# Slot lookups of a GNN layer spread over the whole edge stage, with a lead that falls from five quads to one

## The chip, the cores and the metric

The kernel runs on one core of one Trainium2 chip. The metric is the device time of one execution in microseconds (us), the median of the runs shown.

## The reference

One pre-norm layer of a graph network over 100000 atoms of 256 features and 25000 edges, sorted by `src`:

```python
h = maximum(layernorm(x), 0)                       # 100000 x 256
p = h @ W_in2f
W = (ssp(edge_attr @ Wf1 + bf1) @ Wf2 + bf2) * edge_weight     # ssp(v) = softplus(v) - log 2
m = segment_sum(p[dst] * W, src, num_segments=100000)
m = ssp(m @ Wo1 + bo1) @ Wo2 + bo2
out = x + (h + m)
```

## The kernel before, in words

The 25000 edges are padded to 49 quads (`QUADS`) of 512 edges, 4 tiles (`JT`) of 128 edges each, 196 tiles in all (`TILES`). The 100000 atoms are streamed in 98 groups of 1024 rows, two groups for each quad. There are three stages.

**Setup.** VectorE and TensorE count which atoms occur as `src`, and a table in DRAM (`slot_table`) is made that gives each such atom a compact slot number. `look_idx` holds the place in the table for every edge.

**Edge stage**, a loop over the 49 quads on every engine. The stream part loads `xs` (SyncE), takes statistics (`stream_stats`, L759), normalizes on ScalarE (`norm_stream`, L444), adds a constant row (`add_lone`, L599) and adds and stores (`combine`, L933; SyncE). The edge part gathers the rows of `x` for a quad, projects them, computes the filter, multiplies the two to `msg`, and merges edges of the same atom within a tile pair into `row_now` (`keep_rows` on ScalarE, L463). VectorE's `find_rows(q)` (L909 to L918) then waits for the lookups of quad q and writes `add_idx`, the rows of the DRAM array `segment_sums` to which the quad's messages go. VectorE is in order: in the loop, `find_rows(q - 1)` stands behind `soft_max(q)` and `norm_1(q + 1)` and ahead of `norm_2(q + 1)` and the last two `combine` of quad q.

GpSimd's queue (POOL) holds only indirect DMAs in this stage. There are four kinds of 128 rows each: `gather` (L357, rows of x into `xg`), `look` (L364, one slot number per edge out of the table into `look_now`), `add_rows` (L374, accumulate `row_now` into `segment_sums`), and in the last stage L403. Ahead of the loop POOL issues the gathers of 14 quads and the lookups of 5 (`AHEAD`). Step q of its loop has two halves, w = 0 and 1. A half is a pair of accumulates of quad q, then up to two gathers, then up to two lookups. The first pair of a step waits for `add_idx` of the quad; each pair waits for its rows and until the pair before it has landed (`added`), since two accumulates may hit the same row. The gathers are spread over steps 0 to 43 (`GATHER_QUADS` = 44), 3 or 4 in a step. The lookups of quad q + 5 are issued in step q, four in each of steps 0 to 43. So steps 44 to 48 hold accumulates alone. `look_now` has 8 buffers (`LN`), `row_now` and `add_idx` have 4 (`RN`).

**Last stage.** When all accumulates have landed (`sp.wait_ge(added, 16 * TILES)`), the summed rows are loaded again in 49 quads, go through the output layers and are accumulated into the output (L403).

Of the kernel before, what the change touches and what calls it, by code (L numbers as in the profile page):

```python
# [9 lines left out]
JT = 4  # L10
QE = JT * P
QUADS = -(-EDGES // QE)
TILES = QUADS * JT
# [18 lines left out]
XS, HS, XG, RN, EN = 4, 2, 14, 4, 2  # L32
GATHER_QUADS = QUADS - 5
AHEAD, LN = 5, 8
ONE_HOTS = 4
SETUP_AT = 120
LOG2 = math.log(2.0)
# [6 lines left out]
def build(nc, x, src_cols, dst_cols, attr_t, weight_cols, w_in, wf1, bf1, wf2, bf2, wo1, bo1, wo2, bo2, out):  # L44
# [3 lines left out]
    with ctx:  # L48
        def sb(name, shape, dt=f32):
            return ctx.enter_context(nc.sbuf_tensor(name, shape, dt))  # L50
# [75 lines left out]
        iota_h = sb("iota_h", [P, HIGH], f16)  # L126
        low_hot = sb("low_hot", [P, ONE_HOTS, LOW], f16)
        high_hot = sb("high_hot", [P, ONE_HOTS, HIGH], f16)
        taken = sb("taken", [P, LC, HIGH], f16)
# [111 lines left out]
        def flat(t):  # L241
            return t.rearrange("p a b -> p (a b)")
# [78 lines left out]
        @block.gpsimd  # L321
        def _(pool):
            pool.memset(all_ones[:, :], 1.0).then_inc(const_step, 1)
            pool.memset(ident[:, :], 0.0).then_inc(const_step, 1)
            pool.memset(mask[:, :, :], 1.0).then_inc(const_step, 1)
            pool.memset(ones_h[:, :], 1.0).then_inc(const_step, 1)
            pool.memset(below[:, :], 1.0).then_inc(const_step, 1)
            pool.memset(before[:, :, :], 1.0).then_inc(const_step, 1)
            pool.iota(iota_i[:, :], [[1, HIGH]], base=0, channel_multiplier=0).then_inc(iota_made, 1)
            pool.iota(sum_trash_i[:, :], [[P, JT]], base=SUM_TRASH, channel_multiplier=1).then_inc(iota_made, 1)  # L330
            pool.iota(flat(out_trash_i[:, :, :]), [[P, 2 * JT]], base=OUT_TRASH, channel_multiplier=1).then_inc(iota_made, 1)
            pool.wait_ge(const_step, 6)
            pool.affine_select(out=ident[:, :], in_=ident[:, :], compare_op=ALU.not_equal, fill=1.0, base=0,
                               pattern=[[-1, P]], channel_multiplier=1).then_inc(const_made, 1)
            pool.affine_select(out=mask[:, 1], in_=mask[:, 1], compare_op=ALU.is_ge, fill=0.0, base=0,
                               pattern=[[-1, P]], channel_multiplier=1).then_inc(const_made, 1)
            pool.affine_select(out=below[:, :], in_=below[:, :], compare_op=ALU.is_gt, fill=0.0, base=0,
                               pattern=[[1, P]], channel_multiplier=-1).then_inc(const_made, 1)
            for m in range(4):
                pool.affine_select(out=before[:, m], in_=before[:, m], compare_op=ALU.is_gt, fill=0.0, base=-m * HC,  # L340
                                   pattern=[[1, HIGH]], channel_multiplier=-1).then_inc(const_made, 1)

            def at(idx):
                return bass.IndirectOffsetOnAxis(ap=idx, axis=0)

            def wait_alone(sem, value):
                pool.wait_ge(sem, value)
                pool.sem_inc(pool_waits, 1)

            def gathers_by(q):  # L350
                return XG * JT + (TILES - XG * JT) * min(q, GATHER_QUADS) // GATHER_QUADS

            def gather(t):
                q, j = t // JT, t % JT
                if q >= XG and j == 0:
                    wait_alone(edges_normed, q - XG + 1)
                pool.indirect_dma_start(xg[:, q % XG, j], None, x[:, :], at(dst_i[:, t:t + 1])  # L357
                                        ).then_inc(gathered[q % XG], 16)

            def look(t):  # L360
                q, j = t // JT, t % JT
                if q >= LN and j == 0:
                    wait_alone(add_idx_made, q - LN + 1)
                pool.indirect_dma_start(look_now[:, q % LN, j:j + 1], None, table[:, :], at(look_idx[:, t:t + 1])  # L364
                                        ).then_inc(looked[q % LN], 16)

            def add_rows(q, w):
                if w == 0:
                    wait_alone(add_idx_made, q + 1)
                wait_alone(rows_ready, 2 * q + w + 1)  # L370
                if 2 * q + w > 0:
                    wait_alone(added, (2 * q + w) * 32)
                for j in (2 * w, 2 * w + 1):
                    pool.indirect_dma_start(sums[:, :], at(add_idx[:, q % RN, j:j + 1]), row_now[:, q % RN, j], None,  # L374
                                            compute_op=ALU.add).then_inc(added, 16)

            pool.wait_ge(weights_in[1], 16)
            for t in range(XG * JT):
                gather(t)
            pool.wait_ge(keys_made, 1)  # L380
            pool.wait_ge(table_stored, 16)
            for t in range(AHEAD * JT):
                look(t)
            pool.wait_ge(sums_zeroed, 16 * ZERO_STEPS)
            for q in range(QUADS):
                gathers = range(gathers_by(q), gathers_by(q + 1))
                for w in range(2):
                    add_rows(q, w)
                    for t in gathers[2 * w:2 * w + 2]:
                        gather(t)  # L390
                    if q + AHEAD < QUADS:
                        look((q + AHEAD) * JT + 2 * w)
                        look((q + AHEAD) * JT + 2 * w + 1)

            for h in range(HS):
                pool.wait_ge(out_stored[h], 16 * (GROUPS // HS))
            pool.wait_ge(trash_zeroed, 16)
            for q in range(QUADS):
                wait_alone(f_rows, q + 1)
                if q >= 2:  # L400
                    wait_alone(out_added[(q - 2) % 4], 64 * ((q - 2) // 4 + 1))
                for j in range(JT):
                    pool.indirect_dma_start(out[:, :], at(out_idx[:, q % 4, j:j + 1]), f_out_rows[:, q % 4, j], None,  # L403
                                            compute_op=ALU.add).then_inc(out_added[q % 4], 16)
            for s in range(4):
                pool.wait_ge(out_added[s], 64 * ((QUADS - 1 - s) // 4 + 1))
# [138 lines left out]
        def _(pe):  # L545
# [8 lines left out]
            def count(t):  # L554
                pe.wait_ge(hots_made, t + 1)
                for k in range(LC):
                    ins = pe.matmul(ps_a[:, k, 0:HIGH], low_hot[:, t % ONE_HOTS, bass.ts(k, P)],  # L557
                                    high_hot[:, t % ONE_HOTS], start=(t == 0), stop=(t == TILES - 1))
                ins.then_inc(hots_counted, 1)
# [174 lines left out]
        def _(dve):  # L734
# [74 lines left out]
            def one_hots(t):  # L809
                if t >= ONE_HOTS:  # L810
                    dve.wait_ge(hots_counted, t - ONE_HOTS + 1)
                dve.tensor_scalar(low_hot[:, t % ONE_HOTS], iota_h[:, 0:LOW], low_f[:, t:t + 1], None, ALU.is_equal)  # L812
                dve.tensor_scalar(high_hot[:, t % ONE_HOTS], iota_h[:, :], high_f[:, t:t + 1], None, ALU.is_equal  # L813
                                  ).then_inc(hots_made, 1)
# [269 lines left out]
```

## Time and profile before

| | |
|---|---|
| median of 3 runs | 1415.18 us (1409.41 to 1415.19) |
| the profiled execution | 1419.41 us, its span 1417.6 us |
| setup, to about 152 us of the span | table and one-hot counts |
| edge stage, about 152 to 1003 us | 49 quads |
| last stage, about 1003 to 1418 us | 49 quads |
| busy over the span | PE 86%, DVE 80%, ACT 66%, POOL 73% |

The times in rows are microseconds from the first instruction of the profiled execution. PE is TensorE, DVE VectorE, ACT ScalarE, POOL GpSimd. A POOL row for an indirect DMA shows the time of its issue, not of its transfer.

### The profile page before, as it was taken

What the parts mean: (1) busy time and instruction counts of PE and PEld (TensorE: products, weight loads), DVE (VectorE), ACT (ScalarE), POOL (GpSimd) and SP (SyncE); (2) the same over time, 40 slices, a digit from 0 to 9 for tenths busy, and PEclk for the clock granted to TensorE, in tenths of its full rate; (3) what the DMA queues carried; (4) which work ended last, traced back from release to release, by engine and by line L of the source; (5) the groups of instructions that cost most, each with busy time, mean ns of one, the idle gap of its engine ahead of it and who ended that gap; (6) DMA issues with size and microseconds to landing.
All of it is one profiled execution on the core that took longest, in us unless ns stands there. A gap on an engine that the chain in (4) does not pass through costs nothing.

```text
span 1417.6 us, 19088 instructions
## 1 busy us (share of the span) xinstructions
PE 1212.3 (86%) x5554; PEld 831.5 (59%) x5619; DVE 1129.3 (80%) x3428; ACT 942.7 (66%) x1865; POOL 1033.5 (73%) x804
## 2 busy tenths in 40 slices
PE   7868888888888888888888888885599999999993
PEld 2224666666666666666666666663366767676672
DVE  7998999999999999999999999993145455454542
ACT  0004999989999999999899999994243434344340
POOL 7713577877787777887778877854178888888886
PEclk9988999999999999999999999998699999999997
DMA  9997899999999999999999999995478777777775
GB/s 309 368 352 232 283 307 304 307 294 310 304 296 307 303 298 299 312 309 307 297 305 303 313 307 308 306 271 112 107 124 142 132 143 131 145 135 138 142 103 56
DMA packets 168873, 348.04 MB, mean 246 GB/s; under 512 B 20960, under 2 KB 105920, under 8 KB 168768
## 3 DMA queue, kind: packets, MB, share of 16 engines
q1 hardware_dynamic: 96640, 268.78, 55.2%
q0 software_dynamic: 72128, 78.02, 34.0%
q8 instruction: 45, 0.74, 0.2%
q14 instruction: 60, 0.49, 0.1%
HBM read 163.21 MB, written 183.53 MB: 245 GB/s over the span
## 4 chain that ended last, share of the span: by engine, by line
POOL 32%; DVE 29%; issue 20%; DMA 12%; PE 3%; ACT 2%; SPq 0%; POOLq 0%; DVEq 0%; ACTq 0%
POOL out_rows L403 19%; DMA segment_sums<-row_now,add_idx 8%; DVE stats L759 7%; DVE hs L933 6%; POOL segment_sums L374 5%; POOL look_now L364 4%; DMA xs<-in_x 4%; POOL xg L357 4%; DVE high_hot L813 3%; DVE low_hot L812 2%; DVE stats L766 2%; DVE soft L943 2%; DVE msg L925 2%; DVE equal L902 1%; DVE soft L938 1%
## 5 line engine op out<-in xcount | busy, mean ns | idle before, releaser
L444 ACT ACTIVATE ps_u<-xs,shift,rstd 128x256 f32<-128x256 f32 x784 | 406.2, 564 | 72.6 <-PE ps_u L594 47.3
L374 POOL DMA_INDIRECT segment_sums<-row_now,add_idx x196 | 314.6, 1605 | 116.6 <-issue 55.8
L403 POOL DMA_INDIRECT out_rows<-xg,out_idx x196 | 315.7, 1611 | 92.7 <-issue 64.3
L759 DVE BATCH_NORM_STATS2 stats<-xs 128x6 f32<-128x256 f32 x784 | 269.5, 413 | 7.5 <-DMA xs<-in_x 7.1
L364 POOL DMA_INDIRECT look_now<-slot_table,look_idx x196 | 192.7, 983 | 106.0 <-issue 52.1
L933 DVE TENSOR_TENSOR hs<-ps_u,xs 128x512 f32<-128x512 f32 x392 | 259.0, 682 | 9.4 <-PE ps_u L599 9.3
L357 POOL DMA_INDIRECT xg<-in_x,dst_i x196 | 204.7, 1044 | 59.6 <-issue 58.4
L1012 DVE TENSOR_SCALAR xs<-xs 128x1024 f32<-128x1024 f32 x49 | 35.9, 732 | 198.3 <-ACT xs L523 198.3
L627 PE MATMUL ps_f<-wf_s,soft 128*128 128x256 f32 x784 | 182.3, 386 | 0.0
L717 PE MATMUL ps_u<-wo_s,xs 128*128 128x256 f32 x784 | 179.1, 382 | 2.4 <-DVE xg L1029 2.4
L607 PE MATMUL ps_h<-w_in_s,h_t 128*128 128x256 f32 x784 | 179.9, 383 | 0.0
L599 PE MATMUL ps_u<-lone_parts,all_ones 128*128 128x512 bf16 x328 | 121.2, 386 | 51.6 <-ACT ps_u L444 48.7
L607 PEld LDWEIGHTS ps_h<-w_in_s,h_t 128*128 128x128 f32 x784 | 151.5, 193 | 19.9
L627 PEld LDWEIGHTS ps_f<-wf_s,soft 128*128 128x128 f32 x784 | 144.9, 190 | 28.8 <-issue 11.1
L717 PEld LDWEIGHTS ps_u<-wo_s,xs 128*128 128x128 f32 x784 | 146.4, 192 | 21.4 <-issue 3.2
L599 PEld LDWEIGHTS ps_u<-lone_parts,all_ones 128*128 128x128 bf16 x392 | 38.1, 97 | 134.9 <-ACT ps_u L444 126.7
L523 ACT ACTIVATE xs<-ps_a,bo_c 128x512 f32<-128x512 f32 x50 | 31.6, 684 | 114.8 <-PE ps_a L706 114.8
L523 ACT ACTIVATE xs<-ps_h,bo_c 128x512 f32<-128x512 f32 x48 | 30.4, 684 | 108.1 <-PE ps_h L706 108.1
L428 ACT ACTIVATE h_rows<-xg,shift,rstd 128x256 f32<-128x256 f32 x196 | 101.9, 606 | 0.0
L557 PE MATMUL ps_a<-high_hot,low_hot 128*128 128x392 f16 x392 | 86.7, 344 | 15.2 <-DVE high_hot L813 15.2
L706 PE MATMUL ps_a<-hs,wo_s 128*128 128x512 f32 x200 | 92.4, 606 | 1.2 <-ACT hs L515 1.2
L659 PE MATMUL ps_f<-msg,equal 128*128 128x256 f32 x196 | 61.9, 397 | 32.1 <-DVE msg L925 27.4
(131 smaller groups left out, 1948.4 us busy)
## 6 DMA issues: line engine op xcount, KB each, us to landing
xs<-in_x SPq DMA_DIRECT2D x98, 1024.0 KB
out_rows<-hs SPq DMA_DIRECT2D x98, 1024.0 KB
segment_sums<-zeros SPq DMA_DIRECT2D x5, 5280.0 KB, 43.7
row_now<-segment_sums SPq DMA_DIRECT2D x49, 528.0 KB, 3.9
attr<-in_attr_t SPq DMA_DIRECT2D x49, 128.0 KB
xg<-in_x,dst_i POOLq DMA_INDIRECT x196, 5.8
look_now<-slot_table,look_idx POOLq DMA_INDIRECT x196
segment_sums<-row_now,add_idx POOLq DMA_INDIRECT x196
```

The lines of the kernel that those rows point to most:

```text
L357: pool.indirect_dma_start(xg[:, q % XG, j], None, x[:, :], at(dst_i[:, t:t + 1])).then_inc(gathered[q % XG], 16)
L364: pool.indirect_dma_start(look_now[:, q % LN, j:j + 1], None, table[:, :], at(look_idx[:, t:t + 1])).then_inc(looked[q % LN], 16)
L374: pool.indirect_dma_start(sums[:, :], at(add_idx[:, q % RN, j:j + 1]), row_now[:, q % RN, j], None, compute_op=ALU.add).then_inc(added, 16)
L403: pool.indirect_dma_start(out[:, :], at(out_idx[:, q % 4, j:j + 1]), f_out_rows[:, q % 4, j], None, compute_op=ALU.add).then_inc(out_added ...
L428: ins = act.activation(h_rows[:, j], xg[:, q % XG, j], ACT.Relu, bias=shift[:, q % 2, c:c + 1], scale=rstd[:, q % 2, c:c + 1])
L444: ins = act.activation(ps_u[:, k, bass.ts(i, F)], xs[:, g % XS, a], ACT.Relu, bias=shift[:, q % 2, c:c + 1], scale=rstd[:, q % 2, c:c + 1])
L599: pe.matmul(ps_u[:, n % KC], all_ones[:, :], flat(lone_parts[:, :, :]), start=False, stop=True, skip_group_check=True).then_inc(lone_added, 1)
L607: ins = pe.matmul(rows[:, j], h_t[:, k, bass.ts(j, P)], w_in_s[:, k], start=(k == 0), stop=(k == KC - 1))
L627: ins = pe.matmul(ps_f[:, w, bass.ts(j % 2, F)], soft[:, k, bass.ts(j, P)], wf2_s[:, k], start=False, stop=(j % 2 == 1 and k == KC - 1))
L717: ins = pe.matmul(rows[:, j], f_soft_rows[:, q % 2, k, bass.ts(j, P)], wo2_s[:, k], start=(k == 0), stop=(k == KC - 1))
L759: ins = dve.bn_stats(stats[:, q % 2, h * GA + a], xs[:, g % XS, a])
L933: dve.tensor_tensor(flat(hs[:, g % HS, a:a + 2]), ps_u[:, n % KC], flat(xs[:, g % XS, a:a + 2]), ALU.add).then_inc(part_summed, 1)
```

## The change

POOL still issues five quads of lookups ahead of the loop. The other 176 are spread evenly over steps 0 to 47, 3 or 4 in a step (3.67 on average), where they were four in each of steps 0 to 43. Lookup t stands in step q when `looks_by(q) <= t < looks_by(q + 1)`. The lead of the lookups over the accumulates so falls from five quads in step 0 to one in step 47. Within a step the first two go to the half w = 0 and the rest, one or two, to the half w = 1. Nothing else is changed: no instruction is added or removed, and all buffers are the same.

```diff
 GATHER_QUADS = QUADS - 5
 AHEAD, LN = 5, 8
+LOOK_QUADS = QUADS - 1
...
+            def looks_by(q):
+                return AHEAD * JT + (TILES - AHEAD * JT) * min(q, LOOK_QUADS) // LOOK_QUADS
+
...
             for q in range(QUADS):
                 gathers = range(gathers_by(q), gathers_by(q + 1))
+                looks = range(looks_by(q), looks_by(q + 1))
                 for w in range(2):
                     add_rows(q, w)
                     for t in gathers[2 * w:2 * w + 2]:
                         gather(t)
-                    if q + AHEAD < QUADS:
-                        look((q + AHEAD) * JT + 2 * w)
-                        look((q + AHEAD) * JT + 2 * w + 1)
+                    for t in looks[2 * w:2 * w + 2]:
+                        look(t)
```

## Rows read from the trace of the kernel before

**Rows 1.** Windows: edge stage full, its tail, last stage; busy us, clock, DMA share, GB/s.

```profile
140.00:935.00 795.00, 680.39 (x3333) 498.13 (x3393) 781.24 (x2385) 732.56 (x1512) 615.19 (x503) 1.00 1.00 303
935.00:1003.00 68.00, 37.58 (x185) 27.93 (x186) 32.47 (x98) 35.92 (x74) 29.79 (x20) 0.84 0.63 146
1003.00:1418.00 415.00, 386.30 (x1568) 266.69 (x1568) 190.98 (x441) 157.00 (x245) 315.75 (x196) 0.96 0.72 127
```

**Rows 2.** Timeline of DVE: find_rows of quads 22, 43, 44 to 48 (start, duration).

```profile
538.33 0.16 DVE L918 TENSOR_TENSOR add_idx<-look_now,spare 128x4 int32<-128x4 int32 x1
...
901.68 0.16 DVE L918 TENSOR_TENSOR add_idx<-look_now,spare 128x4 int32<-128x4 int32 x1
...
918.84 0.16 DVE L918 TENSOR_TENSOR add_idx<-look_now,spare 128x4 int32<-128x4 int32 x1
...
936.00 0.16 DVE L918 TENSOR_TENSOR add_idx<-look_now,spare 128x4 int32<-128x4 int32 x1
...
953.10 0.16 DVE L918 TENSOR_TENSOR add_idx<-look_now,spare 128x4 int32<-128x4 int32 x1
...
968.11 0.16 DVE L918 TENSOR_TENSOR add_idx<-look_now,spare 128x4 int32<-128x4 int32 x1
...
975.62 0.16 DVE L918 TENSOR_TENSOR add_idx<-look_now,spare 128x4 int32<-128x4 int32 x1
```

**Rows 3.** Timeline of POOL: step 22 begins at 553.00, its second half at 561.94.

```profile
553.00 1.62 POOL L374 DMA_INDIRECT segment_sums<-row_now,add_idx  x1 [0.30 <-issue]
554.93 1.60 POOL L374 DMA_INDIRECT segment_sums<-row_now,add_idx  x1 [0.30 <-issue]
556.83 1.02 POOL L357 DMA_INDIRECT xg<-in_x,dst_i  x1 [0.30 <-issue]
558.16 0.98 POOL L357 DMA_INDIRECT xg<-in_x,dst_i  x1 [0.30 <-issue]
559.44 0.94 POOL L364 DMA_INDIRECT look_now<-slot_table,look_idx  x1 [0.30 <-issue]
560.69 0.94 POOL L364 DMA_INDIRECT look_now<-slot_table,look_idx  x1 [0.30 <-issue]
561.94 1.62 POOL L374 DMA_INDIRECT segment_sums<-row_now,add_idx  x1 [0.30 <-ACT h_rows L428]
```

**Rows 4.** Timeline of POOL: steps 43 and 44 begin at 915.16 and 933.57.

```profile
915.16 1.62 POOL L374 DMA_INDIRECT segment_sums<-row_now,add_idx  x1 [0.30 <-issue]
...
924.10 1.62 POOL L374 DMA_INDIRECT segment_sums<-row_now,add_idx  x1 [0.30 <-issue]
...
933.57 1.62 POOL L374 DMA_INDIRECT segment_sums<-row_now,add_idx  x1 [0.30 <-issue]
935.50 1.60 POOL L374 DMA_INDIRECT segment_sums<-row_now,add_idx  x1 [0.30 <-issue]
```

**Rows 5.** Timeline of POOL: second half of step 44 to the last pair.

```profile
941.20 1.57 POOL L374 DMA_INDIRECT segment_sums<-row_now,add_idx  x1 [4.10 <-DMA segment_sums<-row_now,add_idx]
943.07 1.55 POOL L374 DMA_INDIRECT segment_sums<-row_now,add_idx  x1 [0.30 <-issue]
...
971.67 1.55 POOL L374 DMA_INDIRECT segment_sums<-row_now,add_idx  x1 [0.30 <-issue]
977.80 1.55 POOL L374 DMA_INDIRECT segment_sums<-row_now,add_idx  x1 [4.58 <-DMA segment_sums<-row_now,add_idx]
...
997.19 1.55 POOL L374 DMA_INDIRECT segment_sums<-row_now,add_idx  x1 [3.06 <-DMA segment_sums<-row_now,add_idx]
```

**Rows 6.** Chain of waits in order of time: start, us, what; around the stage's end.

```profile
971.67 5.20 DMA segment_sums<-row_now,add_idx
...
992.58 3.85 DMA segment_sums<-row_now,add_idx
...
999.05 3.84 DMA segment_sums<-row_now,add_idx
1002.91 3.85 DMA row_now<-segment_sums
```

**Rows 7.** Gathers from issue to landing: whole run; then the median within 880 to 930.

```profile
DMA to landing us min/median/max: 2.9/5.8/9.6
...
xg<-in_x,dst_i POOLq DMA_INDIRECT x10, 5.2
```

**Rows 8.** The same for the gathers issued within 560 to 930.

```profile
DMA to landing us min/median/max: 2.9/4.1/9.6
```

**Rows 9.** Timeline of POOL: second half of step 19.

```profile
508.06 1.62 POOL L374 DMA_INDIRECT segment_sums<-row_now,add_idx  x1 [3.37 <-DMA segment_sums<-row_now,add_idx]
```

## Prediction

> **What bounds the kernel now.** I first cut the span into windows. In the full edge stage DVE is busy 781 of 795 us, the DMA engines are full and POOL issues for 615 us. In the tail from 935 to 1003 us every engine is half idle, and then comes a last stage of 415 us that the change doesn't touch [rows 1]. So only the end of the edge stage matters, and with it the moment at which the last accumulate lands.
>
> Then I looked at two engines' timelines side by side. DVE's `find_rows` gives the pace of the edge stage: 538.33 for quad 22 and 918.84 for quad 44 are (918.84 - 538.33) / 22 = 17.30 us a quad [rows 2]. POOL takes the same time. Step 22 starts at 553.00 and step 43 at 915.16, (915.16 - 553.00) / 21 = 17.25 us a step, and in step 22 each gap between its instructions is 0.30 us: it issues without a break [rows 3, 4]. It runs behind: `add_idx` of quad 22 is ready at 538.49 and POOL uses it at 553.00, 14.5 us later; for quad 43 the lag is 915.16 - 901.84 = 13.3 us [rows 2 to 4]. DVE doesn't care, as its lookups were issued five quads ago and `row_now` has four buffers.
>
> The chain of waits then says what ends the stage. From 935.50 on it is made of accumulates alone: second accumulate of a pair, its landing, the next pair. The start of a second accumulate to the start of the next pair takes 5.70 us (935.50 to 941.20), 6.13 us at its longest (971.67 to 977.80), and 992.58 to 997.19, 4.61 us, when the stream is over [rows 4 to 6]. There are ten pairs in steps 44 to 48, and the last lands at 1002.9. DVE had the last `add_idx` at 975.8 [rows 2, 6]. POOL's lag is thus on the path, by 27 us at the end.
>
> **The change, part by part.**
>
> *Fewer lookups in steps 0 to 43.* They hold 161 instead of 176. One costs 1.25 us (559.44 to 560.69) [rows 3], so 15 x 1.25 = 19 us less POOL work, 0.42 us a step. The lag of 14.5 us at quad 22 would become 14.5 - 22 x 0.42 = 5.3 us, and over the next 21 steps POOL needs 16.83 us where DVE needs 17.30, so that the lag would be gone. Against that, some second halves now hold one gather and one lookup: 1.90 + 1.32 + 1.25 = 4.5 us between the second accumulate's start and the next pair, less than the 4.6 to 6.1 us that a pair needs to land [rows 3, 5, 6]. That costs up to 1.6 us in at most a third of the steps, some 0.3 us a step. What is left of the gain, 0.15 us a step, brings the lag at step 43 to about 2 us. The bounds are about 0.3 us, POOL's gap between two instructions [rows 3], and 5 us.
>
> *Lookups in steps 44 to 47.* Two of them after a pair take 2.5 us, and the pair must wait 4.6 to 6.1 us from its second start in any case, of which 1.9 us are its own issue [rows 5, 6]. So they cost POOL nothing: 2.5 is less than 2.7. The cover goes only where a pair lands within 4.4 us, which the tail never shows.
>
> *The lead.* This is the part with a price. Lookups count from 0, four to a quad. From `looks_by`, the last lookup of quads 38 to 43 stands in the first half of the step before the quad, and that of quads 44 to 48 in the second half of the step before. `find_rows(q)` needs it landed, and behind `find_rows` in DVE's queue stand the rest of the normalization and two `combine`, for which ScalarE, the stream's stores and then TensorE wait. A lookup's landing shows in no row, as nobody waits for one. The nearest rows are gathers, the same kind of DMA with 1 KB instead of 4 bytes a row: 2.9 us at least, 4.1 us as the median of 560 to 930 and 5.2 us just ahead of the tail, 9.6 us at most [rows 7, 8]. I take 5.2 for quad 44 and 4.1 for the tail, where traffic is lighter; 2.9 and 5.8 are the bounds.
>
> *The sum, as one chain.* With a lag of 2 us, step 43 starts at 901.84 + 2 = 903.8 and its second half 8.94 us later [rows 4], at 912.8. The pair (3.83) and two gathers (2.61) later, at 919.2, the last lookup of quad 44 is issued; it lands at 924.4. DVE was there at 918.84: it **waits 5.6 us**, and all that follows on DVE moves by that. In quads 38 to 43 the lookup is issued within 3.83 + 2.61 + 1.25 = 7.7 us of the step's start and lands after 12.9 us plus the lag, ahead of 17.1 us, so there is no wait while the lag is under 4.2 us.
> Step 44 starts at 925.0, its second half at 925.0 + 1.9 + 5.5 = 932.4 (5.5 is the mean of the six gaps from 935.50 to 977.80: 42.3 us less five times the 1.87 us within a pair, over 6 [rows 4, 5]). Its first lookup after the pair completes quad 45: 936.2 + 5.2 = 941.4, against 936.00 + 5.6 = 941.6 on DVE. Quad 46 comes likewise just in time: 953.3 + 5.2 = 958.5 against 953.10 + 5.6 = 958.7.
> Step 46 starts at 959.1, its second half at 966.5; the last lookup of quad 47 is issued at 971.6 and lands at 975.7. DVE would be there at 968.11 + 5.6 = 973.7: it waits 2 us more. In step 47, from 976.2, the second half comes at 976.2 + 1.9 + 5.0 = 983.1, the last lookup of quad 48 at 988.2, landed at 992.3. DVE would have been ready some 10 us before. The last step starts at 992.8, its second pair at 992.8 + 1.9 + 4.6 = 999.3, that pair's second accumulate at 1001.2, and it lands 3.85 us later at 1005.0 [rows 2, 5, 6].
> Before it was 1002.9, so **2.1 us are lost**: POOL makes good about 12 us of lag, and the lookup's trip in front of quads 44, 47 and 48 takes it back. The span of 1417.6 becomes 1419.7 us. The profiled execution took 1419.41 us, 4.2 above the median of the runs; the difference of 2.1 carried to the median 1415.18 gives **1417.3 us**.
>
> By the Trainium skill (DMA: Bandwidth & Descriptors, Anatomy of one DMA) a DMA issued by GpSimd takes about 2.0 us plus its bytes at 436 GB/s. For the accumulates that is 2.3 us where rows show 3.85 to 5.2 [rows 6], so here the rule is too fast by 1.5 us or more; for a lookup it would be 2.0 us, which no row here shows.
>
> **The rivals.**
>
> *Quick lookups.* If a lookup lands in the least that a gather took, 2.9 us, quad 44 stalls for 3.3 us only, the last lookup of quad 47 isn't waited for by more than 1 us, and that of quad 48 lands at 987.7. Then the pairs follow at 988.2 and 994.7 and the end is 1000.4, 2.5 us earlier than before: 1412.7 us. For it: few bytes. Against it: the lookup is issued right behind accumulates and gathers in the same queue. With the skill's 2.0 us (same page and section) the chain would end at 997.8 and give 1410.1 us, an estimate.
>
> *The lookups off the path.* Were quads 47 and 48 bound by rows alone, the pairs would start at 969.1, 976.0, 982.4 and 988.9 and land at 994.6: 8.3 us gained, 1406.9 us. But the last lookup can't be issued before 976.0 + 5.1 = 981.1 and would have to land within a microsecond. Only a change of the pace of the whole stage could bring as much.
>
> *Lookups and accumulates behind one another, slower than before.* All go through one software queue. In steps 43 to 47 each pair may land as late as the slowest of the tail, 6.13 us to the next start, and each lookup at 5.8 us, the median of all gathers [rows 5, 7], while the lag at step 43 is 4 us. Quad 44 then stalls for 8.3 us. Step 46 starts at 961.9 and its last lookup lands at 980.8; step 47 starts at 981.3, the last lookup lands at 1000.2, the last two pairs start at 1000.7 and 1008.7, and with 5.2 us to land the end is 1015.8: 12.9 us lost, 1428.1 us. It decides from a landing of about 5.5 us with gaps of 5.8 us. The same cause works earlier: with over 4.2 us of lag DVE stalls from quad 38 on. For it: in the stage just ahead of the tail DMA queues are full, and before step 22 POOL once waited 3.37 us for a pair although two gathers and two lookups stood behind it [rows 9]. Against it: from 977.80 on gaps are 4.6 us.
>
> That the change doesn't do what it says is excluded: the order of POOL's queue is written out.
>
> **How the numbers follow.** 0.5% is 7.1 us, about what a measurement of this kernel can tell from no change. Chances: forecast 0.50, quick lookups 0.20, lookups off the path 0.06, slower 0.24. The first two lie within 0.5%, so faster 0.06, same 0.70, slower 0.24. The range goes from 1409, the quick case less the spread of the runs before, to 1427, most of the way to the slow case.
>
> **What would show it.** DVE's `find_rows` (L918 before) shows idle time in front of it that ends with the lookups' DMA: about 5 us at quad 44, 2 at quad 47, and over 10 at quad 48. POOL's lag is about 2 us at step 43 instead of 13.3. In steps 44 to 47 two lookups stand behind each pair, and waits for the pair's landing are shorter by as much. The last accumulate lands near 1005, and the last stage takes 415 us as before. Wrong would be: DVE stalling in front of `find_rows` at quads below 44, or a last step that starts before 985.

## The result: slower, and in two groups

The changed kernel takes **1457.55 us** in the median of 5 runs (1429.29 to 1459.62), against 1415.18 us (1409.41 to 1417.65, 5 runs) before. Its executions fall into two groups. Of the 12 taken in all (these and the run called again, below), six lie from 1453.38 to 1459.62 us, five from 1423.80 to 1429.29, and one at 1440.93. The ratio to before, 1.0149 with a 95% interval of 1.0079 to 1.0220, is formed from the two quickest of the first five alone (1429.29 and 1440.93 us); the slower group would be at 1.03. The groups are part of the effect, as the experiments show. The profile is of the slower group (1457.55 us, span 1455.7 us). The quicker one was never caught in a profile.

The windows of the changed kernel, with the columns of [rows 1] (length; busy us of PE, its weight loads, DVE, ACT and POOL; granted clock, DMA share, GB/s):

```profile
140.00:735.00 595.00, 518.89 (x2555) 373.99 (x2553) 587.82 (x1789) 551.44 (x1139) 454.24 (x371) 1.00 1.00 305
...
810.00:960.00 150.00, 110.54 (x469) 80.97 (x469) 107.04 (x332) 101.70 (x210) 91.29 (x76) 0.84 0.77 226
960.00:1044.00 84.00, 52.33 (x233) 39.34 (x232) 44.83 (x129) 46.74 (x95) 44.52 (x34) 0.80 0.62 154
1044.00:1456.00 412.00, 385.52 (x1568) 266.39 (x1568) 191.14 (x441) 157.13 (x245) 315.84 (x196) 0.97 0.73 127
```

A new stretch stands in the middle of the edge stage. From 810 to 960 us DVE is busy 107 of 150 us, where it was busy 588 of 595 us up to 735. Moved data fall from 305 to 226 GB/s. The granted clock of TensorE, 1.00 (its full level, 2.4 GHz) up to 735 us, is 0.84 in the mean here, with TensorE busy 110.54 of 150 us. The lower clock isn't what stops DVE: in this window DVE waited 2.2 us for TensorE and 40.4 us for lookups. DVE's waits over the whole span name the cause; a wait for lookups did not exist before:

```profile
DVE add_idx L922 <- DMA look_now<-slot_table,look_idx: 57.2, 10, 12.9
```

The timeline of DVE shows `find_rows` (L922 now) for quads 0, 37, 38, 39, 44, 45 and 48, with the wait ahead of it in brackets:

```profile
153.68 0.16 DVE L922 TENSOR_TENSOR add_idx<-look_now,spare 128x4 int32<-128x4 int32 x1
...
791.49 0.16 DVE L922 TENSOR_TENSOR add_idx<-look_now,spare 128x4 int32<-128x4 int32 x1
...
815.27 0.16 DVE L922 TENSOR_TENSOR add_idx<-look_now,spare 128x4 int32<-128x4 int32 x1 [5.14 <-DMA look_now<-slot_table,look_idx]
...
836.62 0.18 DVE L922 TENSOR_TENSOR add_idx<-look_now,spare 128x4 int32<-128x4 int32 x1 [3.92 <-DMA look_now<-slot_table,look_idx]
...
956.11 0.16 DVE L922 TENSOR_TENSOR add_idx<-look_now,spare 128x4 int32<-128x4 int32 x1 [12.86 <-DMA look_now<-slot_table,look_idx]
...
977.64 0.16 DVE L922 TENSOR_TENSOR add_idx<-look_now,spare 128x4 int32<-128x4 int32 x1 [4.14 <-DMA look_now<-slot_table,look_idx]
...
1028.89 0.16 DVE L922 TENSOR_TENSOR add_idx<-look_now,spare 128x4 int32<-128x4 int32 x1 [10.79 <-DMA look_now<-slot_table,look_idx]
```

The same of the kernel before, for quads 0 and 37, which the rows above the prediction don't hold:

```profile
155.75 0.16 DVE L918 TENSOR_TENSOR add_idx<-look_now,spare 128x4 int32<-128x4 int32 x1
...
798.55 0.16 DVE L918 TENSOR_TENSOR add_idx<-look_now,spare 128x4 int32<-128x4 int32 x1
```

These rows locate the 38.1 us by which the span grew (1455.7 against 1417.6). Setup is 2.1 us shorter. Quads 0 to 37 take 637.8 us instead of 642.8, 5.0 less. From quad 37 to quad 44 it is 956.11 - 791.49 = 164.6 us instead of 918.84 - 798.55 = 120.3 [rows 2]: **44.3 us lost in seven quads**. From there to the last landing, at 1042.2, it is 86.1 instead of 84.1 us, and the last stage takes 1.2 us less. The sum is 38.0.

In those seven quads POOL doesn't work more, it waits. First its timeline from the second half of step 37 to the start of step 38, then three pieces of the chain of waits. Each piece runs from the issue of the second accumulate of a pair to the landing of the pair:

```profile
814.59 1.62 POOL L378 DMA_INDIRECT segment_sums<-row_now,add_idx  x1 [0.97 <-DMA segment_sums<-row_now,add_idx]
816.51 1.60 POOL L378 DMA_INDIRECT segment_sums<-row_now,add_idx  x1 [0.30 <-issue]
818.41 1.02 POOL L358 DMA_INDIRECT xg<-in_x,dst_i  x1 [0.30 <-issue]
819.74 0.98 POOL L368 DMA_INDIRECT look_now<-slot_table,look_idx  x1 [0.30 <-issue]
821.02 0.94 POOL L368 DMA_INDIRECT look_now<-slot_table,look_idx  x1 [0.30 <-issue]
827.54 1.62 POOL L378 DMA_INDIRECT segment_sums<-row_now,add_idx  x1 [5.58 <-DMA segment_sums<-row_now,add_idx]
```

```profile
816.51 10.23 DMA segment_sums<-row_now,add_idx
...
838.53 8.32 DMA segment_sums<-row_now,add_idx
849.85 8.44 DMA segment_sums<-row_now,add_idx
```

A pair that landed in 3.85 to 5.2 us [rows 6] takes 8.3 to 10.2 us in these pieces, and 6.87 to 10.25 us in all nine that the chain has from 816 to 940 us. The timeline of SyncE's queue tells what else starts then:

```profile
838.21 0.38 SPq L306 DMA_DIRECT2D out_rows<-hs  x1
838.64 0.50 SPq L261 DMA_DIRECT2D xs<-in_x  x1
847.48 0.38 SPq L306 DMA_DIRECT2D out_rows<-hs  x1
847.91 0.47 SPq L261 DMA_DIRECT2D xs<-in_x  x1
```

`find_rows` of quad 39 was let go at 836.62 by a lookup of POOL's step 38. Behind it in DVE's queue stand the last two `combine` of a group (836.82 and 837.50). They end at 838.2, and SyncE at once starts the 1 MB store and the 1 MB load of the next group. POOL, which had issued that lookup in the first half of its step, is just then at the second pair: 838.53, landed 8.32 us later.

### The profile page after: what moved, and what is told of

It reads as the page before. It is cut to its first block, busy times and chain, and to the rows that moved or that the text cites. A ratio compares the mean times of both kernels' runs of the same rounds, so it can differ in the third digit from the quotient of the medians.

```text
span 1455.7 us, 19153 instructions
## 1 busy us (share of the span) xinstructions
PE 1239.9 (85%) x5619; PEld 848.6 (58%) x5619; DVE 1129.2 (78%) x3428; ACT 943.9 (65%) x1865; POOL 1040.7 (71%) x804
## 4 chain that ended last, share of the span: by engine, by line
DVE 40%; POOL 23%; DMA 18%; issue 14%; PE 3%; ACT 2%; SPq 0%; POOLq 0%; DVEq 0%; ACTq 0%
POOL out_rows L407 18%; DVE stats L763 10%; DMA segment_sums<-row_now,add_idx 10%; DVE hs L937 9%; DMA xs<-in_x 6%; DVE high_hot L817 3%; POOL segment_sums L378 3%; DVE soft L947 3%; DVE stats L770 3%; DVE low_hot L816 2%; DVE msg L929 2%; DVE equal L906 2%; DVE soft L942 1%; DMA look_now<-slot_table,look_idx 1%; POOL xg L358 1%
## 5 line engine op out<-in xcount | busy, mean ns | idle before, releaser
L937 DVE TENSOR_TENSOR hs<-ps_u,xs 128x512 f32<-128x512 f32 x392 | 259.8, 682 | 10.4 <-PE ps_u L603 10.2
L358 POOL DMA_INDIRECT xg<-in_x,dst_i x196 | 214.8, 1096 | 59.6 <-issue 55.9
L368 POOL DMA_INDIRECT look_now<-slot_table,look_idx x196 | 188.9, 964 | 95.0 <-issue 54.5
L603 PE MATMUL ps_u<-lone_parts,all_ones 128*128 128x512 bf16 x392 | 150.2, 400 | 98.5 <-ACT ps_u L448 96.0
L710 PE MATMUL ps_h<-hs,wo_s 128*128 128x512 f32 x192 | 86.4, 593 | 1.5 <-ACT hs L519 1.5
```

Source lines behind the costliest of these rows:

```text
L603: pe.matmul(ps_u[:, n % KC], all_ones[:, :], flat(lone_parts[:, :, :]), start=False, stop=True, skip_group_check=True).then_inc(lone_added, 1)
L710: ins = pe.matmul((ps_a, ps_h)[q % 2][:, c], wo1_s[:, k, bass.ts(c, P)], f_sums_t[:, q % 2, k], start=(k == 0), stop=(k == KC - 1))
L937: dve.tensor_tensor(flat(hs[:, g % HS, a:a + 2]), ps_u[:, n % KC], flat(xs[:, g % XS, a:a + 2]), ALU.add).then_inc(part_summed, 1)
```

## Theory and rivals

By lag I mean, as in the prediction, the time from the end of `find_rows` of a quad to the start of POOL's step for it. The theory: POOL's lag behind DVE has two regimes, of 4 to 5 us and of 12 to 14 us. From quad 38 on the changed kernel ties DVE to the first half of POOL's step q - 1. With the small lag that costs a microsecond or two a quad. With the large one DVE stalls in each quad, and the stall makes the stream's transfers start together with POOL's pairs, so that these land late and the lag never shrinks. The rivals: a disturbance from outside makes the slower executions; lookups between accumulates slow these down by themselves; the order in POOL's queue is at fault.

## First experiments: the same again, a longer lead, and the tie alone

**The changed kernel again** (called again).

> The changed kernel as it is. Theory (the lead of one quad closes a loop: find_rows of quad q, from q = 38 on, waits for a lookup that POOL issues in step q - 1, and with POOL's lag above some 4 us VectorE stalls in every quad, its next loads and stores then start together with POOL's second pair, which lands in 8 to 10 us instead of 5, so that steps 38 to 43 take 21 to 24 us instead of 17.2): times scatter between 1429 and 1460 us, and in each profile the loss is as large as the stalls ahead of find_rows (L922). A profile with a lag under 4 us at quad 37 has stalls from quad 44 on only and ends the edge stage near 1010 us. Rival (the slower executions are a disturbance from outside, the clock or the memory): stalls and steps of 38 to 43 look alike in quick and slow executions and the difference is spread over all stages.

Measured: 1426.38 us in the median of 7 (1423.80 to 1458.85), against 1413.53 (29 runs). The profile fell in the slower group, span 1455.3 us, and repeats the first: 59.4 us of waits for lookups in 12 places, from quad 34 on. (The last lookup of quads 34 and 36 stands in the second half of step q - 2; with a lag of 11.5 to 12 us even that was too late, by 2.85 and 1.68 us.) The rival of a disturbance that is spread over all stages falls. This profile can't tell whether the quicker executions have the small lag.

**Lead of at least two quads** (lead2).

```diff
-LOOK_QUADS = QUADS - 1
+LOOK_QUADS = QUADS - 2
```

> LOOK_QUADS = QUADS - 2: the same even spread, 3.74 lookups a step instead of 3.67, but done in step 46, so that the lookups of a quad are always issued two steps ahead of it. Theory (the lead is the whole loss, the spread itself gains): no wait of VectorE for lookups at all, steps of 17 us to the end, last accumulate landed 5 to 8 us before that of the kernel before (995 to 998 us of span, against 1003), 1407 to 1411 us. Rival (lookups between accumulates slow down the accumulates' landing, whatever the lead): as slow as the changed kernel, over 1425 us, with waits for landings in steps 38 to 43 and none on VectorE.

Measured: 1410.31 us (1404.08 to 1419.44, 12 runs), ratio 0.9996 (0.9969 to 1.0023). No execution is above 1420 us, and in the profile (1404.08 us, span 1402.3) DVE has no wait for lookups at all. POOL's lag is 3.7 to 5.7 us from quad 1 to quad 44, and the end of the chain reads:

```profile
982.48 1.55 POOL segment_sums L378
984.03 0.30 issue
984.34 3.89 DMA segment_sums<-row_now,add_idx
988.23 0.02 issue
988.24 3.57 DMA row_now<-segment_sums
```

The last accumulate lands at 988.2, 14.7 us earlier than in the profile of before, more than the 5 to 8 us expected. The two profiles aren't of equal rank, though: this one is of the kernel's fastest execution, that of before was a slower one (1419.41 us), and the medians don't differ. The even spread with lookups between the accumulates to step 46 is thus harmless. One quad more of lead removes the whole loss, and the rival of lookups that slow the accumulates falls. Its times also lie in two groups, six from 1404.08 to 1406.85 and six from 1413.77 to 1419.44. Only the first was profiled, so that the second has the large lag is likely and not shown.

**Lookups of seven quads ahead** (ahead7).

```diff
-AHEAD, LN = 5, 8
+AHEAD, LN = 7, 8
-LOOK_QUADS = QUADS - 1
+LOOK_QUADS = QUADS - 2
```

> The same with seven quads of lookups ahead of the loop instead of five (AHEAD = 7, LOOK_QUADS = QUADS - 2): 168 lookups over 47 steps, 3.57 a step. Theory: the eight more lookups ahead of the loop take 10 us of POOL time where it waited 5 us for the first rows, so step 0 starts 5 us later on POOL and VectorE isn't touched; the lag is then smaller than in lead2 by 8 x 1.25 us less 5 at the end, no stall on VectorE; 1406 to 1411 us. Rival: the start is on the path and costs 5 us, 1415 us.

Measured: 1416.22 us (1411.99 to 1420.75, 12 runs), ratio 1.0031 (1.0014 to 1.0047). The rival held. Step 0 starts 6.2 us behind the first `add_idx` instead of 1.1, and by step 8 the lag is 12.2 us. With it DVE waited for lookups twice, 4.60 us at quad 45 and 1.89 us at quad 48, although the lead is two quads.

**The tie alone, in the order of before** (lock).

```diff
-                dve.wait_ge(looked[q % LN], 64 * (q // LN + 1))
+                for half in looked:
+                    dve.wait_ge(half[q % LN], 32 * (q // LN + 1))
+                if 38 <= q < 44:
+                    dve.wait_ge(looked[0][(q + 4) % LN], 32 * ((q + 4) // LN + 1))
```

The diff is shortened: each quad's lookups count on two semaphores, `looked[0]` for the first two tiles and `looked[1]` for the other two. POOL issues the first two lookups of quad q + 4 in the first half of its step q - 1.

> The kernel before with one wait more and no lookup moved: find_rows of quads 38 to 43 also waits for the first two lookups of quad q + 4, which POOL issues in the first half of step q - 1 (semaphores of the two halves are split for it). Theory (the stalls come from VectorE being tied to POOL's step q - 1, whatever the lookups are for): with the lag of 13 us of the kernel before, VectorE stalls at quads 38 to 43 by about 5 us each, the pairs of the second halves land in 8 to 10 us, steps take 21 to 24 us, and the edge stage ends 15 to 30 us later: 1430 to 1445 us. Rival (the long landings have another cause, such as the changed order in POOL's queue): one stall at quad 38 of some 8 us that brings the lag down to 4 us, then steps of 17.2 us again, 1415 to 1420 us.

Measured: 1420.33 us, in two groups, seven from 1415.79 to 1422.21 and five from 1445.84 to 1448.85. Before, none of 29 was above 1417.16. No lookup is moved here and none is added, so **one wait is enough for the slow group**. The profile is of the first group: a lag of 5.2 us at quad 37, stalls of 1.5 to 2.8 us in five quads, and steps of 18.2 to 20.3 us there. That the second group is the one with the large lag was still to be shown.

## Second experiments: the lag made by hand

Six memsets at step 30, each waited for, hold POOL up for about 9 us:

```diff
             for q in range(QUADS):
...
+                if q == 30:
+                    for n in range(6):
+                        pool.memset(before[:, :, :], 1.0).then_inc(nudged, 1)
+                        pool.wait_ge(nudged, n + 1)
```

**In the changed kernel** (after_nudge).

> The changed kernel with six memsets (some 9 us of POOL time) at the start of step 30, so that POOL's lag at quad 38 is 12 us or more in every execution. Theory (two regimes of lag, of 4 to 5 us and of 12 to 14 us; the large loss comes only with the second, by stalls of VectorE in quads 38 to 43): every execution is now as slow as the slowest of the changed kernel, 1450 to 1460 us, with little scatter. Rival (the lag is no cause; the slow executions are disturbed from outside): the same scatter as without the memsets, 1424 to 1459 us, the middle one 5 us later at most.

Measured: 4 runs from 1456.25 to 1488.39 us, median 1472.95. The group of 1424 to 1429 us is gone. In the profile (1456.25 us) the lag jumps from 4.4 to 13.7 us at step 30, and from quad 38 on stalls, steps of 22 us and landings repeat those of the changed kernel. The two at 1486 and 1488 us weren't foreseen. A lag that is already large at step 30 grows to 22 us, as the next run shows, and I take them for that; no profile shows it.

**With a lead of two quads** (lead2_nudge).

> The kernel with a lead of never less than two quads, with the same six memsets at step 30. Theory: the lag goes to 12 us or more and nobody waits for that; the edge stage ends with POOL behind as in the kernel before, 5 to 9 us later than without the memsets: 1412 to 1418 us. Rival (a large lag alone makes the accumulates land late in steps 38 to 43, whatever the lead): steps of over 20 us there, 1430 us or more.

Measured: 1418.44 us, nine executions from 1413.29 to 1419.40 and three from 1443.87 to 1450.16. By their times the theory fits nine (four of them lie up to 1.4 us above its range) and is too narrow for three. In the profile (1443.87 us) the lag was 13.3 us already before the memsets and 22.7 after them. Then DVE waits for lookups 11 times, 37.1 us in all, with steps of 21 to 22 us at quads 41 to 43. A lead of two quads breaks as well, at a lag of about 20 us. It is the lead in time less the lag that counts.

**With the tie in the order of before** (lock_nudge).

> The kernel before, its find_rows of quads 38 to 43 tied to the lookups of POOL's step q - 1 (as in the run called lock, where the lag was 5 us and the stalls 2 us), with the six memsets at step 30. Theory (tie and lag together make the loop; no changed order is needed): stalls of about 5 us in each of quads 38 to 43, pairs that land in 8 to 10 us, steps of 21 to 24 us, 1440 to 1450 us. Rival (the tie costs one stall that brings the lag down to its limit, then steps of 18.5 us as in lock): 1420 to 1426 us.

Measured: 1448.73 us (1446.85 to 1459.15, 4 runs), ratio 1.0273 (1.0221 to 1.0325). Tie and lag together make the whole loss in every execution, with all lookups five quads ahead. The chain shows the landings from step 38 on:

```profile
828.31 8.99 DMA segment_sums<-row_now,add_idx
840.03 9.79 DMA segment_sums<-row_now,add_idx
852.64 7.53 DMA segment_sums<-row_now,add_idx
862.90 9.85 DMA segment_sums<-row_now,add_idx
```

DVE stalls by 4.5 to 6.7 us in each of quads 38 to 43, and steps 38 to 42 take 21.8 to 24.8 us. The rival, one stall that brings the lag down for good, falls. So does the changed order of POOL's queue as a cause. The steps before the tie speak too: with the same large lag (12.7 to 14.6 us) and the whole stream, steps 30 to 36 took 16.6 to 18.4 us. The lag and the stream's traffic are not enough without the tie.

**The changed kernel with small stores** (nudge_light).

```diff
-                    sp.dma_start(group_rows(out, g), by_span(hs[:, g % HS])).then_inc(out_stored[g % HS], 16)
+                    if g < 70:
+                        sp.dma_start(group_rows(out, g), by_span(hs[:, g % HS])).then_inc(out_stored[g % HS], 16)
+                    else:
+                        sp.dma_start(group_rows(out, g)[:, 0:1, 0:F], by_span(hs[:, g % HS])[:, 0:1, 0:F]
+                                     ).then_inc(out_stored[g % HS], 16)
```

> The changed kernel with the memsets, and from group 70 on (quad 35) the stores of the stream cut to an eighth, 128 KB instead of 1 MB, which leaves most of those rows of the output unwritten. Theory (the pairs of the second halves land late because the 1 MB store and the 1 MB load that VectorE's released combine lets go start together with them): landings fall to 4 to 6 us, steps 38 to 43 to 17 to 19 us, a stall of 1 to 3 us a quad at most, 1415 to 1430 us. Rival (landings are long because of the order in POOL's own queue): stalls and steps as in the run with the memsets alone, over 1445 us.

Measured: 1421.64 to 1465.46 us in 4 runs, of a kernel that leaves most of those rows of the output unwritten. It is not conclusive. The profile is the slowest, with a lag of 22 us before the stores get small, and steps of 18.7 to 21.1 us in quads 38 to 43, between the two theories. Stores alone are part of the matter at most.

## Third experiments: what makes the landings late, and what a small lag costs

**The tie and the memsets, with small stores and loads** (lock_light). To lock_nudge it adds the diff above and the same for `load_x` from group 74 on.

> The kernel lock_nudge (tie of quads 38 to 43 to POOL's step q - 1, with the memsets) with the stream's stores from group 70 on and its loads from group 74 on cut to an eighth, 128 KB each, so most of those rows of the output are unwritten or wrong. Theory (the pairs land late only because the stream's transfers start together with them): second accumulate to the next pair at most 5 us, no wait for landings over 1 us, steps 38 to 43 of 17 to 18 us after one stall at quad 38; 1410 to 1422 us. Rival (the tie itself, or the order in POOL's queue, makes the landings late): steps of 21 to 24 us as in lock_nudge, 1440 us or more.

Measured: 1416.03 us (1411.44 to 1418.53, 10 runs). DVE stalls for lookups for 8.1 us at quad 38, 0.9 at quad 40 and no more, and steps 38 to 42 take 16.6 to 17.9 us. POOL's waits for landed accumulates, first in lock_nudge from 815 to 940 us, then in lock_light from 815 to 925:

```profile
POOL segment_sums L375 <- DMA segment_sums<-row_now,add_idx: 29.6, 8, 5.4
```

```profile
POOL look_now L373 <- DMA segment_sums<-row_now,add_idx: 0.6, 2, 0.3
```

29.6 us have become 0.6, with the order and the waits of both queues the same. **The stream's transfers make the pairs land late.** This run lowers the whole traffic, and can't tell whether it matters that the transfers start just then. The timelines can. In twelve of the profiles (all but the two with small transfers) I compared, up to 930 us, the second accumulate of each pair with the next load `xs` that SyncE issues. Where that load followed within 1.5 us, the next pair waited over 1 us for the landing in 36 of 36 cases, 4.4 us in the mean. Where it followed after 2 to 5 us, that happened in about one case of eight, with a mean wait of 0.3 us. So it is the start together that costs, as far as rows can tell. The window of lock_light, in which 93 GB/s are moved, also lists the median landing of a lookup:

```profile
look_now<-slot_table,look_idx POOLq DMA_INDIRECT x26, 2.5
```

**The lag set back, before and after** (before_reset, after_reset).

```diff
+                if q == 36:
+                    dve.wait_ge(added, q * 64)
                 dve.wait_ge(looked[q % LN], 64 * (q // LN + 1))
```

> The kernel before with one wait more: find_rows of quad 36 waits until all accumulates of quads 0 to 35 have landed, so POOL's lag starts again from 1 us there. Theory: VectorE stands still once for lag plus one step, about 10 to 25 us, the lag afterwards stays under 6 us; steps 36 to 48 run as before, and since the lag of 13 us was on the path of the tail, some of the stall comes back: 1420 to 1430 us. It is the control for the next kernel. Rival (the lag returns at once to 13 us): the same stall and a tail as before, 1430 us and more.

> The changed kernel with the same wait. Theory (with a small lag the changed kernel loses only from quad 44 on: VectorE waits 5 us at quad 44, 2 at 47, 10 at 48): no stall of over 1 us at quads 38 to 43, no time in the 1450s, and 8 to 14 us more than the control, as the quicker executions of the changed kernel stand 12 us above the kernel before. Rival (the loss of quads 38 to 43 doesn't depend on the lag): stalls of 4 to 5 us a quad and 30 us or more above the control.

Measured: before_reset 1414.09 us (1409.42 to 1419.57, 10 runs), ratio 1.0006 (0.9985 to 1.0028); after_reset 1435.46 us (1434.28 to 1438.35, 4 runs), ratio 1.0161 (1.0135 to 1.0187). The control stands still for 11.2 us at quad 36 and loses nothing, less than I expected: its lag falls from 13.4 to 1.7 us (and is back at 5.1 by step 39), and those 12 us had been on the path of the tail. In after_reset, with a lag of 1.7 us at quad 36, no execution is in the slow group, but it stands 21 us above the control, more than the 8 to 14 expected. Its profile has stalls of 1.6 to 2.4 us at quads 38, 41 and 43, then the two shown here, at quads 44 and 48, with 4.3 us at quad 45 and 1.8 at quad 47:

```profile
932.38 0.16 DVE L924 TENSOR_TENSOR add_idx<-look_now,spare 128x4 int32<-128x4 int32 x1 [4.35 <-DMA look_now<-slot_table,look_idx]
...
1004.48 0.16 DVE L924 TENSOR_TENSOR add_idx<-look_now,spare 128x4 int32<-128x4 int32 x1 [10.77 <-DMA look_now<-slot_table,look_idx]
```

So a small lag avoids the large loss, and the smaller one remains. The stall itself explains the rest of the 21 us: at quad 36 DVE stood still for 10.5 us here too, and from step 44 on POOL follows DVE with a lag of only 1.0 us. So the end depends on DVE there, and the stall isn't made good as in the control, where it only used up lag. Without it the median would be about 1435.5 - 10.5 = 1425 us, an estimate; it lies in the quicker group of the changed kernel (1423.80 to 1429.29) and 11 us above the control, within the 8 to 14 expected.

**A version for use: six quads ahead, a lead of two** (ahead6).

```diff
-AHEAD, LN = 5, 8
+AHEAD, LN = 6, 8
-LOOK_QUADS = QUADS - 1
+LOOK_QUADS = QUADS - 2
```

> Lookups of six quads ahead of the loop instead of five, the rest spread evenly to step 46 (AHEAD = 6, LOOK_QUADS = QUADS - 2). The four lookups more take 5 us, in which POOL waited for the first rows. Theory: step 0 starts within 1 us of where it did, POOL has 5 us less to do after it, and the lead is two quads or more: 1403 to 1412 us, at or below lead2. Rival (POOL's start is on the path, as ahead7's 1416 us suggests): step 0 later, the lag of 12 us reached early, 1413 to 1417 us.

Measured: 1408.21 us (1404.06 to 1413.79, 8 runs) against 1413.64 (25 runs), ratio **0.9967** (0.9943 to 0.9991). It beats the changed kernel, and the one before by a third of a percent; the interval ends just below 1. That it is quicker than lead2 (0.9996, 0.9969 to 1.0023) isn't shown, as the intervals overlap. The profile is its slowest execution. Step 0 starts 2.4 us behind its `add_idx`, the lag is 3.8 us at step 15 and goes to 11.6 us at step 19 through waits for landings of 4.34 and 2.60 us in step 18. DVE still waits for lookups there, 1.55 us at quad 45 and 2.39 us at quad 48: a lead of two quads is just short of enough with that lag.

## Why the prediction was wrong, point by point

*What bounds the kernel.* Right. The end of the edge stage decides, the last stage kept its length, and POOL's lag was on the path: before_reset stops DVE for 11.2 us for nothing.

*The lag.* **The step that failed first**: "brings the lag at step 43 to about 2 us", with 5 as the bound. It was 11.5 us in the profile. I took it as a sum that falls by 0.15 us a step. But it is held near 4 to 5 us (lead2, lock) or near 12 to 14 us (again, ahead7, ahead6). The jump comes in two or three steps in which pairs land late: from 6.3 us at step 33 to 11.4 at step 35 here, from 6.3 at step 6 to 11.7 at step 8 in again. The trace of before had one at steps 18 to 20; ahead of it, at steps 1 to 18, its lag was 3.8 to 7.5 us. I read the lag from quad 22 on only, and used the late landing of step 19 [rows 9] only in favour of the slow rival.

*"There is no wait while the lag is under 4.2 us."* The right point, wrongly believed out of reach. With 4.2 us a quad crosses it, and in after_reset DVE stalled by 1.6 to 2.4 us behind steps with a lag of 3.4 to 4.7 us, so the limit was itself a little too high.

*The price once it is crossed.* The slow rival named the cause ("DVE stalls from quad 38 on"), but priced it by a gap of 6.13 us between a second accumulate and the next pair. The gap is 827.54 - 816.51 = 11.03 us, as a stalled DVE starts its transfers with POOL's pairs. I had treated landings as given, and they depend on when others start. That is 44.3 us in seven quads, where my worst case lost 12.9 us in all. The sign that I had named for being wrong, stalls at quads below 44, is there in six of them.

*Stalls from quad 44 on.* Foreseen: 5.6, 0, 2 and over 10 us at quads 44, 45, 47 and 48. Measured in after_reset, where the lag was small: 4.35, 4.3, 1.8 and 10.77. Three of four were right. That of quad 45 was missed for the same reason: in the profile of the changed kernel, step 44 has this after its first pair.

```profile
959.20 1.60 POOL L378 DMA_INDIRECT segment_sums<-row_now,add_idx  x1 [0.30 <-issue]
...
967.87 1.62 POOL L378 DMA_INDIRECT segment_sums<-row_now,add_idx  x1 [4.47 <-DMA segment_sums<-row_now,add_idx]
```

8.67 us, where I put 5.5, and the lookup issued behind that pair landed in 5.92 us, where I put 5.2.

*The landing of a lookup.* I took 4.1 us for the tail. The chain of the changed kernel shows it as it is in the tail, where DVE waits for it:

```profile
1009.86 2.53 DMA look_now<-slot_table,look_idx
...
1026.51 2.36 DMA look_now<-slot_table,look_idx
...
1038.42 3.80 DMA segment_sums<-row_now,add_idx
```

Here the Trainium skill (DMA: Bandwidth & Descriptors, Anatomy of one DMA) with about 2.0 us was nearer than my row of gathers; for the 5.92 us of the lookup at 971.70, with the stream beside it, it wasn't. It would not have saved the forecast, since the loss lay in the accumulates.

*Lookups in the tail cost POOL nothing.* Nothing speaks against it: lead2 issues them to step 46, and the last accumulate of its profile lands at 988.2. In the changed kernel it doesn't help, since DVE waits 10.79 us for those of quad 48.

The same page of the Trainium skill (Queues, rings and completion order) says that each DMA engine takes turns between the queues that have work for it, a packet at a time. The runs fit that, though they can't tell it from another way of sharing: a pair lands in 3.8 us alone (1038.42 in the changed kernel, in the last step) and mostly in 8 to 10 us beside the stream's 2 MB.

*The jump from the small lag to the large one.* No experiment was made of it, but the timelines show how it goes. In the changed kernel the second accumulates of the second pair of step 33 and of the first pair of step 34 were issued just ahead of the next store and load of the stream, and the pairs behind them waited:

```profile
740.54 1.60 POOL L378 DMA_INDIRECT segment_sums<-row_now,add_idx  x1 [0.30 <-DVE add_idx L922]
748.16 1.62 POOL L378 DMA_INDIRECT segment_sums<-row_now,add_idx  x1 [3.41 <-DMA segment_sums<-row_now,add_idx]
750.08 1.60 POOL L378 DMA_INDIRECT segment_sums<-row_now,add_idx  x1 [0.30 <-issue]
761.09 1.62 POOL L378 DMA_INDIRECT segment_sums<-row_now,add_idx  x1 [4.30 <-DMA segment_sums<-row_now,add_idx]
```

```profile
741.69 0.38 SPq L306 DMA_DIRECT2D out_rows<-hs  x1
742.12 0.47 SPq L261 DMA_DIRECT2D xs<-in_x  x1
750.57 0.38 SPq L306 DMA_DIRECT2D out_rows<-hs  x1
750.99 0.47 SPq L261 DMA_DIRECT2D xs<-in_x  x1
```

Ahead of 780 us, where only quads 34 to 36 of some runs had stalled, eight of the twelve profiles have such a jump. Each has a second accumulate that is followed by a load within 1.3 us, with a wait of 2.6 to 4.3 us behind it; the four without a jump (lead2, lock, and after_nudge and lock_nudge ahead of their memsets) have none.

*Left open.* What lets the lag creep up to that point, and why it stays after the jump, isn't shown. The two values lie about half a quad of 17.2 us apart, which is one group of the stream. Nor are they all: after the memsets of lead2_nudge the lag was 22.6 to 23.5 us at steps 30 to 33. The quicker group of the changed kernel has no profile; only after_reset stands for it.

## What to carry to other kernels

A lead is spent twice, by the distance in the queue and by how far the issuing engine is behind; compare it with the largest lag that any execution shows, not with that of an average step. When one in-order engine becomes tied to another, ask which transfers its release starts, and what they then run beside. Spreading the lookups evenly was free here while the last ones kept a lead of two quads and the lag was 4 to 6 us (lead2); with the same lead it cost 1.5 to 4.6 us of stalls at a time with a lag of 11 to 14 us (ahead6, ahead7), and 37.1 us in all with one of about 22 us (lead2_nudge).

## What the runs showed of the hardware

An accumulate pair, from the start of its second issue, lands in 3.80 us alone (1038.42 in the changed kernel), in 4.5 to 5.6 us beside a stream whose transfers don't start with it (783.26 and 791.01 in lock_nudge, 780.04 in the changed kernel; the next in the chain, at 788.34, took 8.64 us all the same), and in 6.87 to 10.25 us while DVE's stalls make a 1 MB store and a 1 MB load start close to it. A lookup of 128 x 4 bytes lands in 2.36 to 2.53 us with little beside it, and took 5.92 us beside the stream.

Two engines that run at the same pace can keep one of several offsets for hundreds of microseconds: here about 4 to 6 us, or 12 to 15 us. Where a wait ties one to the other, executions of one kernel then differ by about 30 us (lock: 1415.79 to 1422.21 and 1445.84 to 1448.85). In the kernel before, without such a wait, the profile has both offsets, and all 29 executions taken beside lock lie within 12.6 us.
